# Attention, gated residual and a table-coded FFN on eight cores: transposes, row scaling, subtractions and low copies put in other places

### What is the reference?

```python
def fake_quant(x, scale, zp):
    q = jnp.clip(jnp.round(x / scale + zp), 0.0, 255.0)
    return (q - zp) * scale
...
q1, q2 = fake_quant(layernorm(x), ...), fake_quant(ctx, ...)
x = x + jnp.tanh(g_xattn) * jnp.matmul(q1, q2)
w = jnp.take_along_axis(lut4, idx, axis=1)   # idx: 4 bits from 4 bit planes
y = jnp.einsum('bsi,oi->bso', layernorm(x), w) + bias
x = x + jnp.tanh(g_ffn) * y
```

### What was edited?

- TensorE's order in the attention: the first chunk's pieces are taken by pairs of tiles, `r_subtract` stands one step earlier, units 0 and 1 are transposed before and in the middle of chunk 1, unit 3 only behind chunk 2's last pieces; the subtractions of units 1 to 3 move with them, and ScalarE's list is put in an order to match.
- x is loaded as four whole tiles instead of eight half tiles.
- All eight normalized half rows are written by GpSimd, during units 5 and 6; before, ScalarE wrote four of them, and GpSimd wrote the others during units 5 to 7.
- On ScalarE, the squares of tiles 2 and 3 over the first 1536 columns stand ahead of the row copies, and the roots stand earlier.
- VectorE takes other numbers of selection steps between the attention's additions (47 instead of 48 until the second pair's factors are done).
- In the FFN, the fills of units 13 and 14 come one half later, each subtraction is issued inside a half instead of behind it, and the low copies of units 12 to 14 come straight behind the high ones.

```diff
 ORDER = ([(0, t) for t in range(NT)] + [(1, t) for t in range(NT)] + [(c, t) for pair in PAIRS for c in (2, 3) for t in pair])
-POOL_ROWS = (1, 3, 5, 7)
-ROWS_AFTER = {(5, 7): (1,), (6, 3): (3,), (7, 2): (5,), (7, 4): (7,)}
+ROWS_AFTER = {(5, 3): (0, 1), (5, 4): (2, 3), (6, 5): (4, 5), (6, 6): (6, 7)}
 Y_BANKS = 2
...

-FILL_AFTER = {9: 8, 12: 9, 15: 10, 18: 11, 20: 12, 23: 13, 25: 14, 28: 15}
+FILL_AFTER = {9: 8, 12: 9, 15: 10, 18: 11, 20: 12, 24: 13, 26: 14, 28: 15}
 SUBTRACT_AFTER = {8: 7} | {half + 1: m for half, m in FILL_AFTER.items() if m != UNITS - 1}
...
         qw_in = [sem(f"qw_in{g}") for g in range(2)]
-        x_in = [[sem(f"x_in{t}_{h}") for h in range(2)] for t in range(NT)]
+        x_in = [sem(f"x_in{t}") for t in range(NT)]
         ctx_in = [sem(f"ctx_in{j}") for j in range(PIECES)]
...
         shift_ready = sem("shift_ready")
-        n_scaled = [sem("n_scaled_act"), sem("n_scaled_pool")]
+        n_scaled = sem("n_scaled")
         b0_ready, masks_made = sem("b0_ready"), sem("masks_made")
...
             for t in range(NT):
-                for h in range(2):
-                    half = slice(h * UI, (h + 1) * UI)
-                    sp.dma_start(xs[:, t, half], x_v[t][:, half]).then_inc(x_in[t][h], 16)
+                sp.dma_start(xs[:, t], x_v[t]).then_inc(x_in[t], 16)
                 if t == 1:
...
                 G.tensor_scalar(row_slot(n), xs[:, t, u * UI:(u + 1) * UI], lnx[:, 0, t:t + 1], lnx[:, 1, t:t + 1],
-                                ALU.mult, ALU.add).then_inc(n_scaled[1], 1)
+                                ALU.mult, ALU.add).then_inc(n_scaled, 1)

...
                 w_high(n)
-                if n == LAST - 2:
+                if n >= EARLY:
                     w_low(n)
...
                     y_scale(Y_AFTER[n])
-                if n >= EARLY and n != LAST - 2:
-                    w_low(n)

...
                 A.activation(x1T[:, o // 2, o % 2], acc[:, Y_BANKS + o % 2], ACT.Identity, bias=ro[:, 1, o:o + 1]).then_inc(x1_out, 1)
-
-            def n_rows(n):
-                t, u = n // 2, n % 2
-                act.wait_ge(ln_ready, 4 + t // 2)
-                if n < ROWS:
-
-                    act.wait_ge(a_done, nth(CH - 1, 1))
-                    if n >= 2:
-                        act.wait_ge(n_full, n - 1)
-                else:
-
-                    act.wait_ge(a_done, len(ORDER))
-                    act.wait_ge(n_full, ROWS)
-                A.activation(row_slot(n), xs[:, t, u * UI:(u + 1) * UI], ACT.Identity, bias=lnx[:, 1, t:t + 1],
-                             scale=lnx[:, 0, t:t + 1]).then_inc(n_scaled[0], 1)

...
             q1_copy(1)
+            scale(1)
             ctx_scale(0, 0)
-            scale(1)
             q1_copy(2)
+            root(3, slice(2, 4))
             q1_copy(3)
-            root(3, slice(2, 4))
             scale(2)
...
             r_low()
-            for j in range(PIECES):
-                ctx_scale(1, j)
+            ctx_scale(1, 0)
+            ctx_scale(1, 1)
+            ctx_scale(1, 2)
+            w_high(0)
+            ctx_scale(1, 3)
+            w_low(0)
             ctx_scale(2, 0)
             ctx_scale(2, 1)
-            w_high(0)
+            w_high(1)
             ctx_scale(2, 2)
-            w_low(0)
+            w_low(1)
             ctx_scale(2, 3)
-            w_high(1)
             ctx_scale(3, 0)
-            w_low(1)
             ctx_scale(3, 1)
             x1_square(0, 0)
+            ctx_scale(3, 2)
             x1_square(1, 0)
-            ctx_scale(3, 2)
+            ctx_scale(3, 3)
             w_high(2)
-            ctx_scale(3, 3)
-            w_low(2)
             x1_square(0, 1)
             x1_square(1, 1)
+            w_low(2)
+            root(4, slice(0, 2))
             w_high(3)
+            x1_square(2, 0)
             w_low(3)
-            root(4, slice(0, 2))
-            n_rows(0)
+            x1_square(3, 0)
             n_high(0)
-            n_rows(2)
             n_high(1)
...
             n_low(3)
-            x1_square(2, 0)
-            x1_square(3, 0)
             x1_square(2, 1)
             x1_square(3, 1)
+            root(5, slice(2, 4))
             w_high(4)
-            root(5, slice(2, 4))
             w_low(4)
-            n_rows(4)
-            n_rows(6)
             n_high(4)
...

-            def x_stats(t, h):
-                dve.wait_ge(x_in[t][h], 16)
-                for j in range(2 * h, 2 * h + 2):
+            def x_stats(t):
+                dve.wait_ge(x_in[t], 16)
+                for j in range(4):
                     a = step(V.bn_stats(st1[:, t, j], xs[:, t, j * NC:(j + 1) * NC]))
-                if h == 1:
-                    after(a)
-                    step(V.bn_aggr(mv1[:, t], st1[:, t].rearrange("p a n -> p (a n)")))
+                after(a)
+                step(V.bn_aggr(mv1[:, t], st1[:, t].rearrange("p a n -> p (a n)")))

...
             tanh_used()
-            x_stats(0, 0)
-            x_stats(0, 1)
+            x_stats(0)
             normal_q1(1, slice(0, 1))
-            x_stats(1, 0)
-            x_stats(1, 1)
+            x_stats(1)
             normal_q1(2, slice(1, 2))
-            x_stats(2, 0)
             some(1)
-            x_stats(2, 1)
-            x_stats(3, 0)
-            x_stats(3, 1)
+            x_stats(2)
+            x_stats(3)
             normal_q1(3, slice(2, 4))
-            some(15)
+            some(12)
             x1_chunk(0)
-            some(6)
+            some(5)
             x1_chunk(1, PAIRS[0])
...
             step(V.tensor_scalar(ro[:, 1], bia[:, :], col(TF), None, ALU.mult))
-            some(3)
+            some(5)
             x1_chunk(1, PAIRS[1])
-            some(6)
+            some(4)
             x1_chunk(2, PAIRS[0])
...
             x1_chunk(2, PAIRS[1])
-            some(5)
+            some(6)
             x1_chunk(3, PAIRS[1])
             mean_n(PAIRS[1])
-            some(1)
+            some(3)
             normal_n(5, PAIRS[1], lambda: some(1))
...

-                by = n in POOL_ROWS
-                pe.wait_ge(n_scaled[by], sum((m in POOL_ROWS) == by for m in range(n + 1)))
+                pe.wait_ge(n_scaled, n + 1)
                 if n == 1:
...
                             w_subtract(LAST, (0,))
+                        if 2 * n + v in SUBTRACT_AFTER and k == 8 * h + 4 * v + 1:
+                            w_subtract(SUBTRACT_AFTER[2 * n + v])
                         if n == LAST and v == 0 and k == 8 * h + 1:
...
                         w_subtract(LAST, (1,))
-                    if 2 * n + v in SUBTRACT_AFTER:
-                        w_subtract(SUBTRACT_AFTER[2 * n + v])
                     if 2 * n + v in FILL_AFTER:
...
             p0, p1 = PAIRS
-            q1_fill(0)
-            q1_fill(1)
-            x1_piece(0, 0, (0,))
-            q1_fill(2)
-            q1_fill(3)
-            x1_piece(0, 0, (1,))
+            for n in range(4):
+                q1_fill(n)
+            x1_piece(0, 0, p0)
             row_sums(p0)
...
             q1_fill(5)
+            q1_fill(6)
             x1_piece(0, 1, p0)
-            x1_piece(0, 0, (2,))
-            x1_piece(0, 1, (2,))
-            q1_fill(6)
             q1_fill(7)
-            x1_piece(0, 0, (3,))
-            x1_piece(0, 1, (3,))
+            x1_piece(0, 0, p1)
+            x1_piece(0, 1, p1)
             row_sums(p1)
             x1_piece(0, 2, p0)
+            r_subtract()
             x1_piece(0, 2, p1)
-            r_subtract()
             x1_piece(0, 3, p0)
             x1_piece(0, 3, p1)
-            for j in range(PIECES):
-                x1_piece(1, j, p0)
             w_fill(0)
+            x1_piece(1, 0, p0)
+            x1_piece(1, 1, p0)
+            w_subtract(0)
+            x1_piece(1, 2, p0)
+            x1_piece(1, 3, p0)
+            w_fill(1)
             x1_piece(1, 0, p1)
             x1_piece(1, 1, p1)
-            w_subtract(0)
+            w_subtract(1)
             x1_piece(1, 2, p1)
             x1_piece(1, 3, p1)
-            w_fill(1)
-            x1_piece(2, 0, p0)
-            x1_piece(2, 1, p0)
-            w_subtract(1)
-            x1_piece(2, 2, p0)
-            x1_piece(2, 3, p0)
+            for j in range(PIECES):
+                x1_piece(2, j, p0)
             x1_piece(3, 0, p0)
...
             x1_piece(2, 1, p1)
-            w_subtract(2)
             x1_piece(3, 2, p0)
             x1_piece(3, 3, p0)
-            w_fill(3)
+            w_subtract(2)
             x1_piece(2, 2, p1)
             x1_piece(2, 3, p1)
+            w_fill(3)
+            x1_piece(3, 0, p1)
             w_subtract(3)
-            x1_piece(3, 0, p1)
             x1_piece(3, 1, p1)
...
             x1_piece(3, 2, p1)

```

### What does the profiler show before the change?

One profiled execution on the slowest core, in us unless ns is written; L12 is line 12 of the kernel. 1 busy time (PEld: TensorE's weight loads), 2 busy tenths in 40 slices (PEclk: granted clock), 3 DMA queues, 4 the chain that ended last, 5 costly groups with the idle time before them and its releaser, 6 DMA issues.

```text
span 246.7 us, 3177 instructions; the slowest of 8 cores (242.0 to 246.7 us)
## 1 busy us (share of the span) xinstructions
PE 198.8 (81%) x1121; PEld 114.4 (46%) x1121; DVE 201.2 (82%) x313; ACT 142.3 (58%) x138; POOL 157.4 (64%) x145
## 2 busy tenths in 40 slices
PE   0024768899999999877967499999999959858994
PEld 0021434444454554545855298745554524425441
DVE  4986999869989995951899946879999999999901
ACT  8448485696888953669643733575737337261230
POOL 8691199940899781960559149899397885974000
PEclk9999989999999999997995899999999999997999
DMA  4999997699999200000000100100001100011011
GB/s 73 248 290 295 373 273 247 165 244 310 320 333 317 72 3 0 3 0 3 0 0 0 45 0 3 43 11 32 4 0 43 43 1 3 0 43 43 3 43 43
DMA packets 14083, 24.45 MB, mean 99 GB/s; under 512 B 2800, under 2 KB 3824, under 8 KB 14064
## 3 DMA queue, kind: packets, MB, share of 16 engines
q1 hardware_dynamic: 14064, 24.19, 32.3%
HBM read 22.09 MB, written 2.10 MB: 98 GB/s over the span
## 4 chain that ended last, share of the span: by engine, by line
PE 45%; DVE 24%; ACT 9%; issue 9%; DMA 6%; POOL 4%; SPq 2%; ACTq 0%; DVEq 0%; POOLq 0%
PE acc L982 21%; DVE leaf L727 15%; DMA xs<-x 6%; PE tp L905 4%; POOL leaf L340 3%; ACT area L529 3%; DVE mk L706 2%; PE acc L1012 2%; PE acc L1013 2%; PE acc L1014 2%; DVE st L757 2%; PE tp L931 2%; ACT unread L473 2%; PE acc L931 2%; PE acc L994 1%
## 5 line engine op out<-in xcount | busy, mean ns | idle before, releaser
L340 POOL TENSOR_SCALAR leaf<-b,lutd,lut 128x1024 f32<-128x1024 uint8 x113 | 133.9, 1196 | 51.2 <-DVE leaf L727 27.6
L727 DVE COPY_PREDICATED leaf<-mk,leaf 128x1024 f32<-128x1024 uint8 (+1 forms) x119 | 142.4, 1242 | 9.6 <-POOL leaf L340 6.4
L982 PE MATMUL acc<-area,q_area 128*128 128x512 f16 x256 | 63.4, 394 | 5.2 <-ACT area L462 4.1
L982 PEld LDWEIGHTS acc<-area,q_area 128*128 128x128 f16 x256 | 25.4, 100 | 35.8 <-issue 4.8
L462 ACT ACTIVATE area<-area,par,der 128x2048 uint8<-128x2048 f32 x16 | 33.2, 2090 | 4.7 <-DMA area<-ctx 4.7
L478 ACT ACTIVATE area<-tp 128x1024 f16<-128x1024 f32 (+1 forms) x9 | 8.4, 929 | 30.3 <-PE tp L905 30.3
L1012 PE MATMUL acc<-area 128*128 128x512 f16 x64 | 24.5, 383 | 0.7 <-ACT area L482 0.7
L1013 PE MATMUL acc<-area 128*128 128x512 f16 x64 | 24.5, 383 | 0.0
L1014 PE MATMUL acc<-area 128*128 128x512 f16 x64 | 24.5, 382 | 0.0
L905 PE MATMUL tp<-ident,leaf 128*128 128x128 f32 x128 | 17.9, 283 | 7.7 <-DVE leaf L727 6.8
L420 ACT ACTIVATE leaf<-b,lut,lutd 128x1024 f32<-128x1024 uint8 x15 | 17.8, 1232 | 5.3 <-DVE b L693 2.8
(11 more groups left out here) (120 smaller groups left out, 264.4 us busy)
## 6 DMA issues: line engine op xcount, KB each, us to landing
area<-ctx SPq DMA_DIRECT2D x16, 1024.0 KB, 11.6
xs<-x SPq DMA_DIRECT2D x8, 512.0 KB, 13.0
out<-q_area SPq DMA_DIRECT2D x8, 256.0 KB, 2.0
qw<-planes SPq DMA_DIRECT2D x4, 256.0 KB, 8.3
lut<-lut SPq DMA_DIRECT2D x1, 64.0 KB, 3.8
par<-par SPq DMA_DIRECT2D x1, 3.0 KB, 2.9
bia<-bias SPq DMA_DIRECT2D x1, 4.0 KB, 15.4
```

Of the source, the lines that this page charges most:

```text
L340: G.tensor_scalar(leaf[:, i] if i else first_leaf(n), b0_bytes(n), lutd[:, n // 2, i:i + 1], lut[:, n // 2, 2 * i:2 * i + 1], ALU.mult, AL ...
L727: V.copy_predicated(L[dst][:, part], mk_bytes[:, bit - 1, part], L[src][:, part]).then_inc(selected, 1)
L982: last = T.matmul(bank(c, t), q1T[:, t, k], q2[:, c % 2, k], start=k == 0, stop=k == KT - 1)
```

### How fast was the old version?

| | |
|---|---|
| time, median of 3 | 247.79 us (247.59 to 248.27) |
| the profiled execution | 248.46 us, span of its slowest core 246.7 us |
| TensorE (PE) busy | 198.8 us, 81% |
| VectorE (DVE) busy | 201.2 us, 82% |
| ScalarE (ACT) busy | 142.3 us, 58% |
| GpSimd (POOL) busy | 157.4 us, 64% |
| the 113 leaves on GpSimd | 133.9 us, 1196 ns each |
| the 119 selections on VectorE | 142.4 us, 1242 ns each |
| TensorE's share of the chain that ended last | 45%; VectorE 24%, ScalarE 9% |

### What happened to the run time?

The kernel now needs 4.7% less time.

The changed kernel took 236.2 and 236.6 us, against 248.0 us for the kernel before: a ratio of 0.9527 (0.9479 to 0.9575), 11.7 us less. The forecast was 242.8 us, with 238.8 as its lower bound. Run once more beside its parts, the changed kernel took 235.7 and 236.0 us, against 250.4 to 250.7 us for the kernel before on that chip, 14.8 us less. The profile shown here is of that second measurement, since in the first one's profiled execution the loads of one core came some 6 us late.

A forecast was written before the change was run, and what follows sets the result against it. Bounds: the second layer norm behind the attention matmuls, and VectorE's selection trees from 165 us on. Layer norm 2.5 and attention order 0.5 make 3 us, plus 2 at the end: 5 us, so 242.8 us, range 238.8 to 247.2.

The forecast's parts named there:

- the layer norm: Second layer norm: earlier squares and rows 4 to 7 made during unit 6 bring the second pair forward, gaining 2.5 us.
- the attention order: Attention ahead of the second layer norm: the new order of pieces gains another half us.
- the end at 2 us: End of the FFN: later fill lets twelve matmuls, 2.6 us, run while TensorE waits; counted as 2 us.
- whole x tiles: Loads of x: whole tiles instead of half tiles may cost some tenths of a us.
- GpSimd as the new limit: Units 6 and 7: GpSimd, carrying all eight rows, makes leaves late and VectorE starves; 249.3 us, slower given 0.10.
- VectorE's trees: From 165 us on: selection trees are the limit, 57.07 of 58 us busy; the 3 us gained ahead reach them in full.

### Why the forecast had the right sign and too small a sum

**The main cause.** The change took waiting from TensorE in nearly every stage of the kernel, and not at the points only that the forecast had priced. Between 20 us and the end, TensorE's idle time fell from 32.3 to 19.8 us on two cores compared, while its busy time stayed within 1.6 us (192.2 and 190.6 us): in the first attention chunk from 8.1 to 4.3 us, in the rest of the attention from 1.0 to nothing, in the layer norm from 11.4 to 7.9 and from there to unit 14's transposes from 7.7 to 3.6; behind these it stayed at 4.0 and 4.1 us, with 12 matmuls fewer. These 12.5 us are most of what those cores gained, 14.1 us, and the time fell by 11.7 us, from 248.0 to 236.2 and 236.6 us. Between the medians of all eight cores the first attention chunk gave 5.0 us, the rest of the attention 1.1, the second layer norm 3.6 and the end of the FFN 3.1. The forecast had counted 0.5 us for the attention, 2.5 for the layer norm and 2 for the end.

**Right in mechanism, low in size: the layer norm.** The forecast said that the squares, taken late by ScalarE, and a row made late by GpSimd held the second pair. Both did. With the squares alone put back, the last low copy of a row stood 31.9 us behind the attention, and with rows 5 to 7 alone put back 31.3 us, against 29.2 us on cores of the changed kernel at full clock. The second of these shows only there: with the rows put back TensorE waited 1.8 us for one, and the time did not change (236.3 and 236.6 us), since the slowest cores of the changed kernel lose time at a low clock in the same stage. The estimate that the second pair's factors come 4 us earlier was close: they stood 15.6 us behind the attention before and 12.4 us after, on the two cores compared. The size of the term was low: the forecast gave this part 2.5 us, from one wait of 2.4 us, and made alone in the kernel before it gave 4.2 us (ratio 0.983). It left out another wait of 1.0 us, for the row ahead, and the lower clock behind the waits (0.88 from 128.0 to 138.4 us on one core).

**Wrong, and the largest miss: the attention order at half a us.** This is the term of the sum that failed most. In the changed kernel the attention ends 6.3 us earlier, at 99.9 instead of 106.2 us on the cores compared. Putting back only the first chunk's order cost 4.5 us on the median core (median span 236.8 against 232.3 us) and made the first chunk 3.9 us longer. The forecast gave the order half a us and named no wait for it. There were waits: over the first chunk, from 20 us to its end, TensorE stood idle for 8.1 us of 33.3, against 4.3 us of 28.4 in the changed kernel, and its granted clock was 0.95 against 1.00. They could be seen in the page of the kernel before, whose slices for TensorE (6.2 us each, busy share in tenths) read 7, 6, 8 and 8 from 25 to 49 us:

```profile
PE   0024768899999999877967499999999959858994
```

**Near the measure of the part alone, by luck: the half us.** The attention's part alone, in the kernel before, brought 1.0 us (ratio 0.996, 0.992 to 1.000), although its attention ended about 4 us earlier. TensorE then waited longer for row 5 (3.6 instead of 2.4 us), and seven of the eight cores ran at a low clock around that wait, so that the stage behind the attention took 36.2 instead of 33.7 us in the median; another 1.0 us went in the later chunks, where TensorE waited for the first two rows (0.6 and 0.95 us). With the new places of rows and squares, and the attention as before, that stage took 29.2 us; with both it took 30.1, so the attention's gain comes through. The forecast did not argue so. As a term of the sum its half us was too small, because another part of the same change removes what would have held the gain back.

**Too low: the end at 2 us.** The forecast counted 2.6 us of matmuls moved into a wait and took some off for the low copy. With the old end put back alone the kernel took 239.8 to 242.1 us, and its median core 3.8 us more than that of the changed kernel. TensorE's waits for VectorE came back, 5.6 instead of 2.6 us, and behind the second one the granted clock was 0.59 in a stretch of 4.2 us. The new end alone, in the kernel before, shortened the way from unit 14's transposes to the end from 22.1 to 19.0 us in the median of the cores. The mechanism was right: on the two cores compared the last stage ran 72 matmuls instead of 84, the twelve that the forecast had counted, and its size was low. No wait for the low copy was added (0.7 us in both kernels).

**Wrong in sign, and small: whole x tiles.** The forecast thought that they might cost some tenths. With half tiles loaded again VectorE waited 1.5 us at tile 2, the first attention chunk ended 1.3 us later in the median and the median core took 0.6 to 0.8 us more, while the slowest core's time did not rise (235.7 to 237.1 us); cores whose clock stayed high from the attention to 190 us ended 0.8 to 3.4 us later than such a core of the changed kernel. The Trainium skill, "DMA: Bandwidth & Descriptors", section "Bandwidth", advises loads of a MiB or more; the wait at the 512 KB loads and none at the 1 MB loads agrees with it.

**Not come true: GpSimd as the new limit.** The forecast's way to a slower kernel was that eight rows make its leaves late. VectorE's wait for GpSimd's leaves behind the layer norm is 5.8 us in the changed kernel and was 6.4 us before. With the new rows alone, in the kernel before, it is there: VectorE waits 6.5 us for a leaf that stands behind the rows in GpSimd's list. In the changed kernel, whose selection steps are dealt out otherwise, only 0.5 us of it is left in that stretch; that the steps are the reason was not shown.

**Right in part: VectorE's trees.** They fill 57.07 of 58 us in both kernels, and from the last low copy of a row to the end of unit 14's transposes both take 83.1 us in the median of the cores. So what is gained ahead of the trees does reach the end, as the forecast said. The wait for leaf buffers stayed, though (5.8 after 6.4 us), and the trees do not set the end alone: the transposes' new places at the end, alone, took the kernel before to 244.5 us in one run, and VectorE's last selection then stood 9.5 us ahead of the end instead of 11.9 to 13.7 us.

**What the range lacked.** Its lower bound of 238.8 us stands for 9.2 us of gain. TensorE's idle time over the whole span, 32.3 us of 224.5 on one core, was there to be read, as a bound on what a new order could take.

### What carries over to other kernels?

Where a change touches one engine's order in many places, add up that engine's idle time stage by stage and ask of every wait whether the change ends it. Then ask what stands behind each wait: a gain upstream arrives only if the next thing waited for moves too, so a part can be worth 1 us alone and several in company, and a sum of terms that are each judged against the old rest comes out too small. Measure the parts both ways, alone and taken away.

### What did the runs show of the hardware?

A wait of TensorE can cost more than its length. In one execution, core 3 waited 1.98 us ahead of the same matmuls for which core 0 waited 1.06 us; its granted clock was then 0.59 on average over 6 us, mostly its lower level of 1.2 GHz, against 1.00 on core 0, and its first chunk ended 2.8 us later. (Its span was no longer than core 0's, 236.1 against 236.7 us, since core 0 had low stretches later, at about 110 and 134 us, and core 3 did not.) The Trainium skill, "TensorE: Matmul & The Clock Gate", Part 1, says that the array's clock is throttled to 1.2 GHz when it has been idle; the trace agrees, with the number above.

Which core pays differs from execution to execution, and so the cores of one kernel fall into steps. In the changed kernel, the seven cores with a low stretch at about 107 or 130 us took 231.9 to 233.7 us, and the one without took 230.3 us. A low stretch at about 107 us made the way from the attention to the last low copy of a row 30.9 instead of 29.2 us long. The fastest core did have one at about 190 us, where TensorE waits for VectorE anyway, and it cost nothing: the stage took 82.2 us, as on a core of the kernel with half tiles that had no low stretch at all. Since the slowest core sets the time, a small gain on every core, like that of the loads, can be lost to sight among these steps.
